# One-hots of layer 2 moved from SBUF to PSUM, and a wait ahead of each gather

**Trace summary.** One profiled execution on the slowest core, in us unless ns is written; L12 is line 12 of the kernel. 1 busy time (PEld: TensorE's weight loads), 2 busy tenths in 40 slices (PEclk: granted clock), 3 DMA queues, 4 the chain that ended last, 5 costly groups with the idle time before them and its releaser, 6 DMA issues. The chain is left out here.

```text
span 14492.7 us, 159766 instructions
## 1 busy us (share of the span) xinstructions
PE 11631.0 (80%) x59997; PEld 10383.7 (72%) x59997; DVE 9478.5 (65%) x11333; ACT 5040.2 (35%) x5481; POOL 9666.6 (67%) x8316
## 2 busy tenths in 40 slices
PE   4878557777799999997888688868887788868886
PEld 4777446666488989986777577757776677767775
DVE  4555435555387878886777577757777577757775
ACT  2333223333377778871222122222222122212222
POOL 4666545445388888875777577757776677757775
PEclk9999778888699999998999799989999899979998
DMA  5222211111222222221222122212222122212221
GB/s 178 74 76 74 47 42 53 53 53 49 84 78 78 77 78 80 81 75 52 70 71 70 49 72 70 71 54 65 70 71 72 46 70 70 70 55 70 70 71 56
DMA packets 591080, 1001.18 MB, mean 69 GB/s; under 512 B 173310, under 2 KB 433019, under 8 KB 572011
## 3 DMA queue, kind: packets, MB, share of 16 engines
q1 hardware_dynamic: 284075, 702.46, 13.5%
q0 software_dynamic: 290784, 295.40, 9.2%
q10 hardware_dynamic: 15936, 0.65, 0.1%
HBM read 621.40 MB, written 418.90 MB: 72 GB/s over the span
## 5 line engine op out<-in xcount | busy, mean ns | idle before, releaser
L1958 POOL DMA_INDIRECT l3g<-TQ,srcs x4480 | 5288.6, 1180 | 2192.7 <-issue 1277.7
L2076 PE MATMUL ps<-qs,oh 128*128 128x384 f32 (+1 forms) x26880 | 5697.1, 364 | 0.0
L2076 PEld LDWEIGHTS ps<-qs,oh 128*128 128x128 f32 x26880 | 4964.9, 193 | 80.7 <-issue 5.3
L2234 DVE TENSOR_REDUCE l3g<-ps 128x32 f32<-128x416 f32 x3360 | 1880.9, 582 | 1996.7 <-PE ps L2076 1284.2
L1827 PE MATMUL ps<-l2mm,l2oh 128*128 128x408 f32 (+1 forms) x12544 | 2444.1, 355 | 195.9 <-DVE l2mm L1899 170.3
L1811 POOL DMA_INDIRECT l2g<-Y,place x1568 | 2141.8, 1366 | 640.9 <-issue 477.4
L1827 PEld LDWEIGHTS ps<-l2mm,l2oh 128*128 128x128 f32 x12544 | 2347.5, 190 | 275.3 <-DVE l2mm L1899 203.0
L2154 ACT COPY l3o<-l3of 128x1792 f32<-128x1792 f32 x280 | 984.2, 3515 | 3714.2 <-DVE l3of L2265 3714.2
L2226 DVE SCALAR_TENSOR_TENSOR oh<-mneg,ramp,one 128x1536 fp32r<-128x1536 f16 x1120 | 2024.1, 1807 | 2.0 <-DMA mneg<-KG 2.0
L2071 PE MATMUL ps<-l3ot,less 128*128 128x416 bf16 x3360 | 1188.5, 354 | 835.1 <-DVE l3g L2234 674.0
L1899 DVE TENSOR_TENSOR l2mm<-l2hl,l2m 128x1768 fp32r<-128x1768 f32 x784 | 1513.3, 1993 | 28.3 <-PE ps L1827 22.3
(11 more groups left out here) (352 smaller groups left out, 8349.4 us busy)
## 6 DMA issues: line engine op xcount, KB each, us to landing
W<-l3o SPq DMA_DIRECT2D x140, 1792.0 KB
mneg<-KG SPq DMA_DIRECT2D x280, 384.0 KB
l3g<-TQ,srcs POOLq DMA_INDIRECT x4480
l3t<-AT SPq DMA_DIRECT2D x140, 448.0 KB
W<-l1o SPq DMA_DIRECT2D x28, 952.0 KB
l0e<-U_a SPq DMA_DIRECT2D x28, 896.0 KB
S<-RX SPq DMA_DIRECT2D x49, 512.0 KB
W<-l0e SPq DMA_DIRECT2D x28, 896.0 KB
```

The lines of the kernel that those rows point to most:

```text
L1958: e.indirect_dma_start(G3[s][:, j, :], None, TQ, bass.IndirectOffsetOnAxis(ap=srcs[:, c * C + j:c * C + j + 1], axis=0)).then_inc(z3[f"g{s ...
L2076: x_ = e.matmul(ps[k % 3][:, 0:32 * n], OH[k // SB][:, g, 128 * (k % SB):128 * (k % SB) + 128], QS[:, p, 32 * n0:32 * (n0 + n)], start=Fal ...
L2234: e.tensor_reduce(G3[r // KP % 3][:, C - KP + r % KP, :], ps[r % KP % 3][:, 0:32 * PH].rearrange("p (h f) -> p f h", f=32), AXX, ALU.max). ...
```

**Old kernel.**

- median of 3 runs: 14,512.61 us (14,503.06 to 14,536.31)
- profiled execution, its own time: 14,494.76 us
- profiled execution, span: 14,492.7 us
- TensorE busy, of the span: 11,631.0 us (80%)
- VectorE busy: 9,478.5 us (65%)
- GpSimd busy: 9,666.6 us (67%)
- layer 2, first gather issued: 3,891.07 us
- layer 2, sums read out of PSUM: 6,540.92 us
- granted TensorE clock, 3,915 to 6,535 us: 0.99

**Computes.**

```python
def _L2_gnn_ref(x, edge_index, pseudo, weight, root_weight, bias):
    ...
    row, col = (edge_index[0], edge_index[1])
    basis, idx = spline_basis_deg1(pseudo)          # 4 weights and 4 of 25 cells per edge
    x_j = x[col]
    h = jnp.zeros((n * K_TOT, x.shape[1]), dtype=x.dtype)
    for s in range(S):
        keys = row * K_TOT + idx[:, s]
        h = h + jax.ops.segment_sum(basis[:, s, None] * x_j, keys, num_segments=n * K_TOT)
    h = h.reshape(n, K_TOT, x.shape[1])
    out = jnp.einsum('nki,kio->no', h, weight)
    deg = jax.ops.segment_sum(jnp.ones(row.shape[0], x.dtype), row, num_segments=n)
    out = out / jnp.clip(deg, 1.0)[:, None]
    out = out + x @ root_weight + bias
    return out
```

**Patch.** The two buffers of the one-hots of the high part, bf16 in SBUF before, become float32 views of two PSUM banks. The issue of a gather additionally waits, from the 29th column on, until the multiply has made the products of the columns up to 26 or 27 places ahead of it (`mk` counts pairs of columns).

```diff
-            M5 = [sb(ph, f"l2m5_{i}", [128, C2, 2, PH], BF16) for i in range(2)]
+            M5 = [ps[6 + i][:, 0:2 * C2 * PH].rearrange("p (c k h) -> p c k h", k=2, h=PH) for i in range(2)]
...
                 if u >= 3:
                     e.wait_ge(*z2.at("prod", u - 2))
                 for j in range(C2):
+                    if j0 + j >= 2 * C2:
+                        e.wait_ge(*z2.at("mk", (j0 + j) // 2 - C2 + 1))
                     e.indirect_dma_start(G2[s3][:, j, :], None, cells,
                                          bass.IndirectOffsetOnAxis(ap=place[:, j0 + j:j0 + j + 1], axis=1)).then_inc(
                         z2[f"g{s3}"], 16)
```

**Effect.** Change in run time: +2.2%.

The change makes the kernel slower: 14,830.65 us median (14,809.3 to 14,872.17, 8 runs) against 14,513.52 us of the kernel before on the same chip, a ratio of 1.022 (95% interval 1.0205 to 1.0235), or 317 us more. The forecast was 14,340 us.

What follows compares the result with a forecast made beforehand. TensorE was taken to bound layer 2: 112 x 21.48 = 2,406 us, plus about 31 us of transposes and 10 us of gaps, is 2,447 against about 2,620 us, some 173 us less. Forecast 14,340 us, between 14,315 and 14,405 us.

Steps and rivals of the forecast that it cites:

- The pace before: Layer 2: GpSimd's gather issues set the pace, 14 columns taking 14 x 1.67 = 23.4 us, with VectorE waiting for them.
- The issue time: Layer 2 gathers: about 0.95 us an issue during the multiply instead of 1.60, at most 17.5 us for 14 columns.
- The multiply and the wait: Layer 2: a PSUM operand changes VectorE's 19 to 20 us a batch little; the new gather wait costs nothing.
- Both are then under TensorE's 21.5 us, and TensorE sets the pace: Layer 2, 14 columns: GpSimd's issues (at most 17.5 us, plus some) and VectorE (19 to 20 us) both stay below TensorE.
- The rival: Layer 2: multiply still slows issues, gathers keep 23.4 us, PSUM reads or paced start add 0.2 us a batch: 14,535 us.
- The size of the sum: Layer 2: 2,447 us against about 2,620 us before, some 173 us less.
- The term of 31 us for the transposes: Layer 2: about 31 us of transposes added to the 2,406 us of TensorE's products.
- that of 10 us for gaps: Layer 2: 10 us of small gaps added to the products and transposes.

**Why the prediction was wrong.**

**The pace before.** That GpSimd's issues paced layer 2 was right: VectorE waited 467.7 us for gathers before the change and 17.0 us after it.

**The issue time.** The forecast was that a gather would be issued in about 0.95 us while the multiply runs, because the multiply would read one operand from PSUM. It was right: 0.95 us in the timeline, 0.997 us in the mean against 1.366 us before. The Trainium skill says in "SBUF — State Buffer", section "Who interferes with whom", that a VectorE instruction with two SBUF inputs contends with a GpSimd instruction that reads SBUF, and one with at most one SBUF input, outside the two-port modes, doesn't; both halves agree with the traces (1.60 and 0.95 us an issue).

**The multiply and the wait.** That the multiply would cost the same was right (1.993 and 1.990 us), and so was that the new wait costs little: with the one-hots in SBUF and the wait alone the kernel took 0.9997 of the time before (0.9984 to 1.001), and with the one-hots in PSUM and no wait it was still 2.6% slower.

**The step that failed** is "Both are then under TensorE's 21.5 us, and TensorE sets the pace". It took the 21.5 us that TensorE needs for a batch as fixed, whatever GpSimd does. Faster issues made unbroken rows of twelve gathers 1.25 us apart, where before, after the first row of the layer, there were never more than six, and such rows hold up TensorE. After about 13 us of a row TensorE starts an instruction only every 0.7 us, without waiting for anything, and its count of finished columns comes late. VectorE and ScalarE, whose own counts came within 0.02 us, stand because they wait for it: VectorE's multiplies began 781 us later in all than the end of what they wait for. Everything resumes about 3.3 us after the row's last gather. A batch came to 2,951.7 / 112 = 26.4 us instead of 21.5. Of the 328.9 us that the layer grew, gaps of TensorE that no wait explains are 309.3, slower products at a granted clock of 0.94 instead of 0.99 are 104.2, and shorter waits give 84.6 back.

**The main cause is shown by pacing the gathers:** with the one-hots in PSUM and each gather held until TensorE had used the column 30 places back, so that gathers stand 1.5 us apart, the gaps fell from 309.3 to 6.9 us and the kernel took 14,264 us, 0.9849 of the time before (0.9825 to 0.9873). With a small fill on GpSimd behind each gather, which put 0.09 us more between them, the loss fell from 2.2% to 0.55%. With 256 instead of 896 bytes a row, and with 64 instead of 128 rows a gather, it stayed (14,852 and 14,722 us in single runs). The same section of the Trainium skill says that DMA never contends with a compute engine, and that TensorE and ScalarE never wait on anyone. No run here tells whether the ports of SBUF have a part in the stall. Taken as a rule for timing, it fails for TensorE, which close gathers made start late; ScalarE was late only behind TensorE's counts.

**The rival was missed too.** The way to the other side that the prediction named, issues still slow beside a PSUM operand, didn't happen. A slower kernel came by a way it gave no thought to: GpSimd being quicker than the rest can bear.

**The size of the sum.** Forecast for the layer were 2,447 us from 2,620. Where TensorE does set the pace, in the paced kernel, its products stretch over 2,407.8 us, with the transposes in it and hardly a gap. The term of 31 us for the transposes, and that of 10 us for gaps, were too much: the gain of the paced kernel is 214 us, not 173.

**Left open.** What close gathers hold up inside TensorE, the start of its instructions, the sending of its counts or something ahead of both, no run here separates; the delivery of counts as a whole is not it, as those of VectorE and ScalarE came on time. In the paced kernel two things changed at once, as the gathers stand further apart and also stop when TensorE is late; the run with the fill shows only a part of the first by itself. Nor was it tried whether such rows would do the same with all operands in SBUF, as there the multiply itself breaks them up. Where between 1.34 and 1.5 us, or between six and twelve gathers, the effect sets in was not measured either.

**What to carry to other kernels.**

When a change takes the brake off an engine that issues indirect DMAs, ask what rhythm it will have without it, and pace it to the engine that then sets the end: here the same change is worth 2.2% more time with the gathers in close rows and 1.5% less with them spread. In the profile such a stall shows as "issue" and "remote" idle on several engines at once, ending together just after a row of gathers; that is the sign to look at the engine that was made faster, and not at the ones that stall. Several engines idle at once need not all be slowed: here two of the three only waited for the late counts of the third. If a gain comes with waits that grow elsewhere (28.3 to 830.6 us before the multiply), look at one batch of the timeline across all engines before judging the idea.

**What the runs showed of the hardware.**

- A row of gathers from GpSimd, each of 128 rows and one every 1.25 us, slowed TensorE after about 13 us of it (10 to 11 gathers) to one instruction every 0.7 us in the stall shown, and the effect ended 3.3 us after the last issue. In the changed kernel a row of 17 gathers at the start of the layer, right behind one of 18, cost TensorE 14.4 us at one go, between 3,933.8 and 3,949.8 us.
- TensorE's counts came late with it, in the stall shown more than 8 us after the last product of the column had started; counts of VectorE and ScalarE came within 0.02 us, and both engines started within 0.1 us of the late count there.
- It depended on the distance of the gathers (309.3 us of gaps at 1.25 us, 202.9 us at 1.34 us, 6.9 us at a mean of 1.525 us) and neither on their bytes (114.8 or 32.8 kB) nor on their rows (128 or 64).
- Stalls of TensorE cost twice: besides the gaps the granted clock fell to 0.94, and the same products took 104.2 us more; in the paced kernel, without gaps, it was 1.00.
